# In the scan, the second half of a chunk's mask products stands behind the next chunk's product with the state, and the gate, the squares and y's high and low parts go by halves

**Trace summary.** One profiled execution on the slowest core, in us unless ns is written; L12 is line 12 of the kernel. 1 busy time (PEld: TensorE's weight loads), 2 busy tenths in 40 slices (PEclk: granted clock), 3 DMA queues, 4 the chain that ended last, 5 costly groups with the idle time before them and its releaser, 6 DMA issues. The chain is left out here.

```text
span 1085.3 us, 14913 instructions
## 1 busy us (share of the span) xinstructions
PE 1019.7 (94%) x4885; PEld 806.2 (74%) x4885; DVE 735.9 (68%) x1142; ACT 434.6 (40%) x793; POOL 127.0 (12%) x178
## 2 busy tenths in 40 slices
PE   5799999998799999999678999999999999999998
PEld 3667788886477677667567888888888888888886
DVE  5873949485577877878455757476784758757466
ACT  3442535365557666766333323232231322323221
POOL 1100040000243344243100000000000000000000
PEclk8899999999799999999889999999999999999999
DMA  7652253314434433443750203021252501202001
GB/s 232 207 178 84 75 171 123 97 49 126 158 108 138 164 131 126 154 164 99 269 213 1 78 0 116 0 77 39 85 185 77 191 3 35 81 0 97 0 1 78
DMA packets 74767, 114.26 MB, mean 105 GB/s; under 512 B 5104, under 2 KB 46064, under 8 KB 74736
## 3 DMA queue, kind: packets, MB, share of 16 engines
q1 hardware_dynamic: 66176, 88.71, 25.0%
q0 software_dynamic: 8560, 25.17, 7.1%
HBM read 78.20 MB, written 35.65 MB: 105 GB/s over the span
## 5 line engine op out<-in xcount | busy, mean ns | idle before, releaser
L88 PE MATMUL ps<-gT_h,gu_h 128*128 128x512 f32 x512 | 200.9, 392 | 10.3 <-DVE gu_l L1563 6.8
L89 PE MATMUL ps<-gT_l,gu_h 128*128 128x512 f32 x512 | 200.4, 391 | 0.0
L90 PE MATMUL ps<-gT_h,gu_l 128*128 128x512 f32 x512 | 200.3, 391 | 0.0
L1631 DVE TENSOR_TENSOR hid<-sg,ps 128x512 f32<-128x512 f32 x64 | 43.8, 686 | 143.8 <-PE ps L90 95.6
L88 PE MATMUL ps<-hT_h,win_h 128*128 128x512 f32 (+1 forms) x288 | 118.5, 412 | 6.0 <-ACT xraw L639 5.9
L88 PEld LDWEIGHTS ps<-gT_h,gu_h 128*128 128x128 f32 x512 | 97.0, 190 | 31.4 <-issue 7.1
L90 PE MATMUL ps<-hT_h,win_l 128*128 128x512 f32 (+1 forms) x288 | 115.0, 399 | 0.0
L89 PE MATMUL ps<-hT_l,win_h 128*128 128x512 f32 (+1 forms) x288 | 114.7, 398 | 0.0
L90 PEld LDWEIGHTS ps<-gT_h,gu_l 128*128 128x128 f32 x512 | 96.9, 189 | 20.3
L89 PEld LDWEIGHTS ps<-gT_l,gu_h 128*128 128x128 f32 x512 | 97.0, 189 | 20.1
L1549 ACT ACTIVATE hs_h<-hid 128x512 fp32r<-128x512 f32 x64 | 39.6, 630 | 169.1 <-DVE hid L1608 92.9
(11 more groups left out here) (205 smaller groups left out, 1750.4 us busy)
## 6 DMA issues: line engine op xcount, KB each, us to landing
xz_scratch<-stage SPq DMA_DIRECT2D x72, 256.0 KB, 2.3
ffn_raw<-w_gu SPq DMA_DIRECT2D x32, 512.0 KB, 3.3
xz<-xz_scratch SPq DMA_DIRECT2D x16, 640.0 KB, 4.6
xz<-xz_scratch SPq DMA_DIRECT2D x16, 512.0 KB, 3.6
ffn_raw<-w_down SPq DMA_DIRECT2D x16, 512.0 KB, 4.2
win_raw<-w_in SPq DMA_DIRECT2D x8, 580.0 KB, 4.8
wm<-w_mod POOLq DMA_DIRECT2D x4, 1024.0 KB, 7.2
xres<-x SPq DMA_DIRECT2D x16, 256.0 KB, 2.9
```

What stands on the lines that cost most here:

```text
L88: pe.matmul(out, lh, rh, start=(start and i == 0), stop=False)
L89: pe.matmul(out, lh, rl, start=False, stop=False)
L90: last = pe.matmul(out, ll, rh, start=False, stop=(stop and i == n - 1))
L1631: dve.tensor_tensor(hid[:, j, :], sg[:, j % 2, :], up_bank[j % 2], ALU.mult)\
```

**Timings so far.**

| what | value |
|---|---|
| time, median of 3 runs | 1088.9 us |
| time of the profiled execution | 1086.91 us |
| its span in the profile | 1085.3 us |
| busy PE, DVE, ACT, POOL (share of the span) | 94%, 68%, 40%, 12% |
| mean granted clock of TensorE | 0.978 of full speed |
| first and last seen start of the product with the state in the trace from 370 us on | 371.1 and 513.7 us |

**Computes.**

```python
# L = 2048 tokens, 16 heads of 64, state 128
CB = jnp.einsum('bclgn,bcsgn->bcgls', Cc, Bc)
Y_diag = jnp.einsum('bcgls,bgHcls,bcsgHp->bclgHp', CB, Lmat, xdt)      # the mask products
states = jnp.einsum('bcsgn,bgHcs,bcsgHp->bcgHpn', Bc, decay_states, xdt)
...                                                                    # carry * decay + states
Y_off = jnp.einsum('bclgn,bcgHpn,bgHcl->bclgHp', Cc, prev, jnp.exp(dA_cs))  # the product with the state
y = (Y_diag + Y_off).reshape(b, l, NHEADS, HEADDIM) + x * D_skip[None, None, :, None]
y = y.reshape(b, l, D_INNER)
y = y * jax.nn.silu(z)                                                 # the gate
yg = y.reshape(b, l, NGROUPS, D_INNER // NGROUPS)
yg = yg * jax.lax.rsqrt(jnp.mean(yg * yg, axis=-1, keepdims=True) + EPS)
y = yg.reshape(b, l, D_INNER) * norm_w
return y @ out_proj_w.T
...
x = x + ga * mixer(h); h = layernorm(x) * (1 + cb) + sb; x = x + gb * ffn(h)
```

**Modification.** TensorE's mask products are split into heads 0 to 7 and heads 8 to 15. Heads 8 to 15 of chunk c are made in the body of chunk c+1, right behind its product with the state. VectorE gates the first half of y at the end of body c, and the second half in body c+1 behind the scaling of `yoff`; it makes y's low part in two halves, the second behind two groups of the mask. ScalarE makes the high part and the squares by halves: high 0, squares 0, two groups of the decay, high 1, the modulation of g, squares 1. The output projection waits for the low part by halves. The last chunk has all of it in its own body. The semaphores are split by half to match. Left out below are SyncE's two waits and VectorE's calls at the end, which only follow the new names.

```diff
@@ -1121,11 +1121,13 @@
                                       pair_flat.rearrange("p (h d) -> p h d", h=NH),
                                       by_head(chunk_cols(mx.grown, c), HD), ALU.mult).then_inc(sem("off_scaled"), 1)
                     if prev:
-                        low_y(c - 1)
+                        gate_half(c - 1, 1 - r, 1, False)
+                        low_y(c - 1, 0)
                     if nxt:
                         mask_cb(c + 1)
                         mask_decay(c + 1, 1 - r, (0, 1))
                     if prev:
+                        low_y(c - 1, 1)
                         sum_squares(c - 1)
                     if nxt:
                         mask_decay(c + 1, 1 - r, (2, 3))
...
@@ -1140,33 +1142,34 @@
                     if prev:
                         finish(c - 1, 1 - r)
                         deviation(c - 1, 1 - r)
-                    gate_y(c, r, prev)
-
-                def gate_y(c, r, prev):
-
-                    for half in range(2):
-                        tiles = slice(half * CT // 2, (half + 1) * CT // 2)
-                        part = dx[:, r, tiles, :]
-                        dve.wait_ge(sem("y_summed"), c * 2 + half + 1)
-                        dve.wait_ge(sem("dx_made"), c + 1)
-                        dve.tensor_tensor(part.rearrange("p t l -> p (t l)"), y_pair[:, half, :],
-                                          part.rearrange("p t l -> p (t l)"), ALU.add).then_inc(sem("skip_added"), 1)
-                        dve.wait_ge(sem("skip_added"), c * 2 + half + 1)
-                        if half == 0:
-                            if prev:
-                                dve.wait_ge(sem("y_squared"), c)
-                                dve.wait_ge(sem("y_low"), c)
-                            dve.wait_ge(sem(f"z_loaded{r}"), turn(c, r) * 16 + 16)
-                        ins = dve.tensor_tensor(y[:, tiles, :], part, xz[:, r, NXBC + tiles.start:NXBC + tiles.stop, :],
-                                                ALU.mult)
-                    ins.then_inc(sem("gated"), 1)
-
-                def low_y(c):
-                    dve.wait_ge(sem("y_high"), c + 1)
-                    dve.tensor_tensor(y_l[:, :, :], y[:, :, :], y_h[:, :, :], ALU.subtract).then_inc(sem("y_low"), 1)
+                    gate_half(c, r, 0, prev)
+                    if not nxt:
+                        gate_half(c, r, 1, False)
+
+                def gate_half(c, r, half, prev):
+
+                    tiles = slice(half * CT // 2, (half + 1) * CT // 2)
+                    part = dx[:, r, tiles, :]
+                    dve.wait_ge(sem(f"y_summed{half}"), c + 1)
+                    dve.wait_ge(sem("dx_made"), c + 1)
+                    dve.tensor_tensor(part.rearrange("p t l -> p (t l)"), y_pair[:, half, :],
+                                      part.rearrange("p t l -> p (t l)"), ALU.add).then_inc(sem(f"skip_added{half}"), 1)
+                    dve.wait_ge(sem(f"skip_added{half}"), c + 1)
+                    if prev:
+                        dve.wait_ge(sem("y_squared1"), c)
+                        dve.wait_ge(sem("y_low1"), c)
+                    dve.wait_ge(sem(f"z_loaded{r}"), turn(c, r) * 16 + 16)
+                    dve.tensor_tensor(y[:, tiles, :], part, xz[:, r, NXBC + tiles.start:NXBC + tiles.stop, :],
+                                      ALU.mult).then_inc(sem(f"gated{half}"), 1)
+
+                def low_y(c, half):
+                    tiles = slice(half * CT // 2, (half + 1) * CT // 2)
+                    dve.wait_ge(sem(f"y_high{half}"), c + 1)
+                    dve.tensor_tensor(y_l[:, tiles, :], y[:, tiles, :], y_h[:, tiles, :], ALU.subtract)\
+                       .then_inc(sem(f"y_low{half}"), 1)
 
                 def sum_squares(c):
-                    dve.wait_ge(sem("y_squared"), c + 1)
+                    dve.wait_ge(sem("y_squared1"), c + 1)
                     for level, n in enumerate((CT // 2, CT // 4)):
                         dve.tensor_tensor(ysq[:, 0:n, :], ysq[:, 0:n, :], ysq[:, n:2 * n, :], ALU.add)\
                            .then_inc(sem("squares_step"), 1)
...
@@ -1264,26 +1268,31 @@
                     act.wait_ge(sem(f"g_stored{r}"), turn(c, r) * 32 + 32)
                     act.activation(g_h[:, r, :], g[:, :], ACT.Copy).then_inc(sem("g_high"), 1)
 
-                def high_y(c):
-                    act.wait_ge(sem("gated"), c + 1)
-                    if not (isinstance(c, int) and c == 0):
+                def high_y(c, half):
+                    tiles = slice(half * CT // 2, (half + 1) * CT // 2)
+                    act.wait_ge(sem(f"gated{half}"), c + 1)
+                    if half == 0 and not (isinstance(c, int) and c == 0):
                         act.wait_ge(sem("out_ready"), c)
-                    act.activation(y_h[:, :, :], y[:, :, :], ACT.Copy).then_inc(sem("y_high"), 1)
-
-                def square_y(c):
-                    if not (isinstance(c, int) and c == 0):
+                    act.activation(y_h[:, tiles, :], y[:, tiles, :], ACT.Copy).then_inc(sem(f"y_high{half}"), 1)
+
+                def square_y(c, half):
+                    tiles = slice(half * CT // 2, (half + 1) * CT // 2)
+                    if half == 0 and not (isinstance(c, int) and c == 0):
                         act.wait_ge(sem("squares_summed"), c)
-                    act.activation(ysq[:, :, :], y[:, :, :], ACT.Square).then_inc(sem("y_squared"), 1)
+                    act.activation(ysq[:, tiles, :], y[:, tiles, :], ACT.Square).then_inc(sem(f"y_squared{half}"), 1)
 
                 def body(c, r, prev, prev2, nxt):
                     if prev:
-                        high_y(c - 1)
+                        high_y(c - 1, 0)
+                        square_y(c - 1, 0)
                     if nxt:
                         decay(c + 1, 1 - r, (0, 1))
+                    if prev:
+                        high_y(c - 1, 1)
                     if prev2:
                         modulate_g(c - 2, r)
                     if prev:
-                        square_y(c - 1)
+                        square_y(c - 1, 1)
                     if nxt:
                         decay(c + 1, 1 - r, (2, 3))
                     if prev2:
...
@@ -1301,8 +1310,10 @@
                 keep_b(0)
                 skip_part(0, 0)
                 over_chunks(act, body)
-                high_y(NCH - 1)
-                square_y(NCH - 1)
+                high_y(NCH - 1, 0)
+                high_y(NCH - 1, 1)
+                square_y(NCH - 1, 0)
+                square_y(NCH - 1, 1)
                 modulate_g(NCH - 2, 0)
                 high_g(NCH - 2, 0)
                 centre(NCH - 1, 1)
...
@@ -1345,10 +1356,12 @@
 
 
 
-                    pe.wait_ge(sem("y_low"), c + 1)
+                    pe.wait_ge(sem("y_low0"), c + 1)
                     parts = [(y_h[:, t, :], y_l[:, t, :], mx.wo_h[:, t, :], mx.wo_l[:, t, :]) for t in range(CT)]
                     bank = last_out_bank if isinstance(c, int) and c == NCH - 1 else out_bank
-                    three_pass(pe, bank, parts[:6], stop=False)
+                    three_pass(pe, bank, parts[:CT // 2], stop=False)
+                    pe.wait_ge(sem("y_low1"), c + 1)
+                    three_pass(pe, bank, parts[CT // 2:6], start=False, stop=False)
                     pe.wait_ge(sem("squares_summed"), c + 1)
                     pe.matmul(ss_ps, ysum[:, :], ones[:, 0:1], start=True, stop=True).then_inc(sem("rms_ready"), 1)
                     if nxt:
...
@@ -1361,6 +1374,14 @@
                     for kt in range(KT):
                         last = pe.transpose(out_bank[:, kt * P:(kt + 1) * P], xn[:, kt * P:(kt + 1) * P], ident[:, :])
                     last.then_inc(sem("x1_turned"), 1)
+
+                def mask_products(r, half):
+
+                    for h in range(half * NH // 2, (half + 1) * NH // 2):
+                        y_h_rows = y_flat[(h % 2) * HD:(h % 2 + 1) * HD, h // 2 * P:(h // 2 + 1) * P]
+                        ins = pe.matmul(y_h_rows, xtok[:, r, h * HD:(h + 1) * HD], M[:, r, h, :],
+                                        start=False, stop=True, skip_group_check=True)
+                    ins.then_inc(sem(f"y_summed{half}"), 1)
 
                 def body(c, r, prev, prev2, nxt):
 
...
@@ -1370,6 +1391,8 @@
                         last = pe.matmul(pair[:, n, :], xz[:, r, CT + 1, :], state[:, n * 512:(n + 1) * 512],
                                          start=True, stop=True)
                     last.then_inc(sem("off_ready"), 1)
+                    if prev:
+                        mask_products(1 - r, 1)
                     if prev2:
                         turn_x1(c - 2, r)
                     if nxt:
...
@@ -1400,16 +1423,13 @@
 
                     pe.wait_ge(sem("M_ready"), c * 4 + 4)
                     if prev:
-                        pe.wait_ge(sem("skip_added"), c * 2)
+                        pe.wait_ge(sem("skip_added1"), c)
```

(18 more changed lines are left out.)

**Outcome.** Change in run time: +0.52%.

The changed kernel takes 1094.91 us (median of 5 runs, 1093.15 to 1096.6) where the kernel before took 1088.71 us in the same series: ratio 1.0052, 95% interval 1.0034 to 1.0071. It is slower, by 6.2 us. Its profiled execution took 1096.6 us (span 1095.0 us), the slowest of its five, so differences of whole spans overstate the loss.

The account below looks back on a forecast made before the run. The prediction held that no engine alone sets the scan's pace, TensorE and VectorE waiting for each other in turn. It summed 2.0 + 1.4 - 0.9 = 2.5 us more: 1091.4 us, range 1087.0 to 1095.5.

Parts of the forecast that it names:

- The product with the state starts and ends earlier, and TensorE's wait for yoff is covered: TensorE, each chunk: product starts at about 417.3 instead of 418.19; covers the yoff wait, 0.5 us a chunk at most.
- The second gate ends later and g's modulation follows it, so the late gate makes g late: VectorE to ScalarE, each chunk: gate ends at about 422.0 instead of 420.33, g at 424.2 instead of 423.79.
- The centring starts where it did: ScalarE, each chunk: the prediction has no term for the centring and gives no size.
- g's modulation is 0.4 us later, 0.2 us of it is hidden, and VectorE's chain neither gains nor loses, so 0.1 to 0.2 us a chunk: Scan chunks: projection waits for g, partly hidden by the state wait; VectorE's chain within 0.1; about 2 us over 14 chunks.
- In the last chunk's body g waits for the late gate in full, 1.4 us: Last chunk's body: no decay stands ahead of g's modulation, so it waits for the late gate in full, about 1.4 us.
- The last projection starts 0.9 us sooner: End of the scan: the halves let the last projection start some 0.9 us sooner.
- The rival: TensorE keeps the 0.5 us of its wait for yoff in each chunk, 1082 us: 14 chunks: projection not waiting for g, TensorE keeps 0.5 us each, about 1082 us; faster by over 0.2%: chance 0.22.

**Why the prediction was right in direction and range, and where it failed.**

The forecast was slower by 2.5 us, 1091.4 us, with a range of 1087.0 to 1095.5; measured were 1094.91 us, slower by 6.2 us, near the upper end. The main cause of the loss is the order on ScalarE. The change puts half of y's squares, 0.56 us, ahead of g's modulation, on top of the high part and the decays that stood there before, and TensorE's output projection waits for g. This uses up the 0.47 us that ScalarE had waited in each chunk, and after that a stall of 0.4 us on GpSimd, which came with it, counts in full. With 0.5 us taken out again (g's modulation put ahead of the second half of the high part, and nothing else changed) a chunk fell from 16.13 to 15.84 us (15.72 before the change), and the changed kernel took 1088.84 us, which can't be told from the kernel before (ratio 0.9985 to 1.0017). Below, x1 is VectorE's row that adds the mixer's output to x, once a chunk; the numbers are from one chunk in the middle of the scan where nothing else is said. Point by point:

- *The product with the state starts and ends earlier, and TensorE's wait for yoff is covered.* Right. It starts 1.9 us after x1 instead of 2.5 (422.34 - 420.44 and 418.19 - 415.65), and the wait is gone from the list. It is worth nothing, as TensorE then stands before its projection: in 12 chunks it waits 5.5 us for g.
- *The second gate ends later and g's modulation follows it, so the late gate makes g late.* The first half was right (6.6 us after x1, about 6.35 us forecast), the second failed for the chunks of the loop. With the mask products and gates back in their own chunk and only the halves kept, the kernel still took 1093.46 us, and its chunk was 16.30 us long. In the changed kernel the second high half started 0.5 us after the gate's end, since ScalarE was busy without a gap from the centring on. What g waited for was ScalarE's own queue: before, ScalarE waited 0.47 us for the gate and then made the high part (1.06 us), the decays and g; now it makes half of the high part, half of the squares (0.56 us), the decays, the other half of the high part and g. Whether this half of the squares behind g would do as well was not tried.
- *The centring starts where it did.* The forecast took this for granted, without saying so, and it is the step that was left out. The loop is this: GpSimd's power for the rms, its rows to the centring, ScalarE's row to g, TensorE's projection to the next rms. In the kernel before a turn was 6.11 + 4.79 + 4.85 = 15.75 us, with 0.47 us of ScalarE's waiting inside the 4.79; in the changed one 6.39 + 4.85 + 4.85 = 16.09 us (418.36 to 424.75, to 429.60, to 434.45), with no waiting in it on ScalarE. In the mean of 12 chunks all of the growth is in the first leg (6.07 to 6.46 us), and ScalarE's leg is as long as it was (4.84 and 4.85 us), for its added work only filled the gap. x1 followed the power for the rms after 2.1 us instead of 2.7, so GpSimd's small operations came 0.6 us later against x1. The first gate now started ahead of them where it had started just behind one, and one of them took 0.4 to 0.5 us longer in each chunk; the centring started 4.3 us after x1 instead of 3.4. With g's modulation put ahead of the high half, x1 came 2.4 us after the power again and no small operation was held up that long. With the small operations put ahead of the weighing on GpSimd instead, the chunk fell from 16.13 to 15.82 us and the time to 1091.62 us. So the loss in the loop needs both, the full row on ScalarE and the stall on GpSimd.
- *g's modulation is 0.4 us later, 0.2 us of it is hidden, and VectorE's chain neither gains nor loses, so 0.1 to 0.2 us a chunk.* This term was sized too small by a factor of two to four: 0.41 us a chunk. In the mean of 12 chunks the projection started 0.86 us later after x1 (9.21 instead of 8.35), and 0.46 us of it was hidden, as x1 came that much sooner after the power for the rms. VectorE's sums of squares started 9.66 us after x1 instead of 9.12.
- *In the last chunk's body g waits for the late gate in full, 1.4 us.* Right, and the only place where the late gate costs: the projection started 8.47 us after x1 instead of 7.18, 1.3 us later. But the step grew by 2.8 us (16.15 instead of 13.31 us). The other 1.5 us had no term in the forecast: TensorE stood for 3.08 us, and the granted clock was at 1.2 GHz afterwards, matmuls of 0.63 us instead of 0.40 us for about 3 us. With the mask products and gates back in their place this step took 13.33 us at the full clock. With g put ahead of the high half the late start was gone and the lower clock stayed: 14.75 us. TensorE had waited 1.72 us there, and 2.10 us in the kernel before, after which the clock did not fall, so the length of this one wait does not decide it. It fell in all four kernels with the move and in none of the four without; by what part of the move is open.
- *The last projection starts 0.9 us sooner.* Right, the step was 1.3 us shorter (13.25 instead of 14.55 us), and the same in every kernel with the halves.
- *The rival: TensorE keeps the 0.5 us of its wait for yoff in each chunk, 1082 us.* It fell. (The 0.5 us were the weight load's wait; the matmuls had waited 0.3 us.) Even with g ahead of the high half and the small operations early, a chunk took 15.84 us, and in it TensorE's turn of x waited 0.4 us for the state, the end of VectorE's row.

By these terms the sum is 5.4 + 2.8 - 1.3 = 6.9 us, against 6.2 us measured. In the profiled execution the first x1 was a further 2.3 us late, 0.4 us of it already there at the scan's first scaling of yoff; the granted clock fell once more between 288 and 292 us there (0.79 of full speed, before 1.00). In the other kernels with the halves it was 0.8 to 1.6 us late. What of that is the change's and what is one execution's was not tried, nor was the move without any halves.

**What to carry to other kernels.**

When an operation is split so that its halves can start sooner, write down what now stands ahead of each later operation on the same engine: a piece that is put ahead of an operation for which another engine waits can hold that engine up, although no data ties the two. An engine that waits 0.5 us in each chunk can be a loop's only slack, and once that gap is filled with "free" work, a stall elsewhere in the loop counts in full. A term of an edge chunk is worth its own look, as the work that covers a wait in the loop is missing there, and a wait there can cost clock on top.

**What the runs showed of the hardware.**

VectorE and GpSimd held each other up where VectorE's operation had both inputs in SBUF; the one that had started later took longer. Beside a gate (`dx` and `xz`) that started up to 0.2 us ahead of them, GpSimd's 128x1 operations took 0.94 us instead of 0.56 and 0.68 instead of 0.19. The other way round, the gate took 1.82 us instead of 0.69 beside GpSimd's weighing, which started 0.6 us ahead of it and kept its 1.90 us. Beside the scaling of yoff, with one of its inputs in PSUM, neither took longer (1.22 and 1.90 us). In the kernel before GpSimd's power of 0.56 us started 0.17 us ahead of the gate, and both kept their time (0.56 and 0.69 us).

The same stall stands in the loop of the kernel before, and no run of this study touched it. GpSimd's power for the rms took 0.93 us in its chunks, each time beside VectorE's `g_l<-g,g_h` (both inputs in SBUF), and 0.58 us in chunk 0, where nothing of VectorE ran beside it:

```profile
303.30 0.58 POOL L1054 TENSOR_TENSOR rms<-rms,neghalf 128x1 f32<-128x1 f32 x1 [9.40 <-DVE rms L1181]
...
412.82 0.68 DVE L1194 TENSOR_TENSOR g_l<-g,g_h 128x512 fp32r<-128x512 f32 x1
...
412.98 0.93 POOL L1054 TENSOR_TENSOR rms<-rms,neghalf 128x1 f32<-128x1 f32 x1 [9.16 <-DVE rms L1181]
```

The Trainium skill, page "SBUF — State Buffer", section "Who interferes with whom", says that a VectorE instruction with two SBUF inputs contends with a GpSimd instruction that reads SBUF, that the ports they share are an exclusive lock, and that the order of issue decides who is blocked. The rows with a wait agree, in both directions. The row of the kernel before does not fit an exclusive lock for the whole instruction: the gate that started behind the power ended 0.3 us after it and took no longer than 0.69 us, and the measurement decides. The cost was 0.4 us in a 0.56 us operation, and 15 us in the kernel before with the weighing moved into the second gate (1103.87 us).
